# A layernorm stage between two layers: factors of two batches in one pass, and eight token buffers in place of four

### What is the reference?

```python
def _layernorm(x, axis=-1, eps=1e-05):
    m = jnp.mean(x, axis=axis, keepdims=True)
    v = jnp.var(x, axis=axis, keepdims=True)
    return (x - m) / jnp.sqrt(v + eps)

def _rmsnorm(x, w, eps=1e-06):
    return x * jax.lax.rsqrt(jnp.mean(x * x, axis=-1, keepdims=True) + eps) * w
...
    x = x + _L0_ffn_ref(_layernorm(x, axis=-1), ...)
    x = x + _L0_attn_b_ref(_layernorm(x, axis=-1), L0_attn_b_norm_w, ...)
    # inside _L0_attn_b_ref(x, norm_w, Win, ...):
    res = x
    h = _rmsnorm(x, norm_w)
    u = h @ Win + b_in
...
```

### What does the change do?

The ten GpSimd instructions are made once for two batches (PAIR = 2), on 128x2x4 values in place of 128x4, after the statistics of both are in. VectorE's order becomes the statistics of batches 2k and 2k+1, and then the normalising of batches 2k-2 and 2k-1. The token buffers, and with them the statistics, means and factors, are eight in place of four (XS). The buffers of h, of hT and the PSUM sets stay as they are.

```diff
--- before.py
+++ after.py
@@ -1192,7 +1192,7 @@
     ident = c["ident"]
     groups = NTOK // SEQ
     primed = []
-    XS, SETS = 4, 4
+    XS, SETS, PAIR = 8, 4, 2
     with ExitStack() as ctx:
         def sb(name, shape, dt=F32):
             return ctx.enter_context(nc.sbuf_tensor(f"n_{name}", shape, dt))
@@ -1209,10 +1209,10 @@
         stats = sb("stats", [P, XS, TILES, 6])
         mv = sb("mv", [P, XS, TILES, 2])
         scale = sb("scale", [P, XS, TILES])
-        veps = sb("veps", [P, TILES])
-        rstd = sb("rstd", [P, TILES])
-        square = sb("square", [P, TILES])
-        lowered = sb("lowered", [P, TILES])
+        veps = sb("veps", [P, PAIR, TILES])
+        rstd = sb("rstd", [P, PAIR, TILES])
+        square = sb("square", [P, PAIR, TILES])
+        lowered = sb("lowered", [P, PAIR, TILES])
         ps = ctx.enter_context(nc.psum_tensor("n_ps", [P, 2 * SETS, 512], F32))
         weights_in = sem("weights_in")
         x_loaded = [sem(f"x_loaded{u}") for u in range(XS)]
@@ -1247,20 +1247,22 @@
                 ins.then_inc(chain, 1)
                 pool.wait_ge(chain, START + done[0])
 
-            for g in range(groups):
-                mean, var = mv[:, g % XS, :, 0], mv[:, g % XS, :, 1]
-                pool.wait_ge(mv_ready, START + g + 1)
-                link(pool.tensor_scalar(veps[:, :], var, LN_EPS, None, ALU.add))
-                link(pool.tensor_tensor(rstd[:, :], veps[:, :], c["power"][:, :], ALU.pow))
-                link(pool.tensor_tensor(square[:, :], var, rstd[:, :], ALU.mult))
-                link(pool.tensor_tensor(square[:, :], square[:, :], rstd[:, :], ALU.mult))
-                link(pool.tensor_scalar(square[:, :], square[:, :], EPS, None, ALU.add))
-                link(pool.tensor_tensor(scale[:, g % XS, :], square[:, :], c["power"][:, :], ALU.pow))
-                pool.tensor_tensor(scale[:, g % XS, :], scale[:, g % XS, :], rstd[:, :], ALU.mult)\
-                    .then_inc(scale_ready, 1)
-                link(pool.tensor_tensor(lowered[:, :], mean, rstd[:, :], ALU.mult))
-                pool.tensor_scalar(gain[:, g, :], rstd[:, :], 1.0, None, ALU.add)
-                link(pool.tensor_scalar(shift[:, g, :], lowered[:, :], -1.0, None, ALU.mult))
+            power = c["power"][:, :].unsqueeze(1).broadcast_to([P, PAIR, TILES])
+            for g in range(0, groups, PAIR):
+                of, now = slice(g % XS, g % XS + PAIR), slice(g, g + PAIR)
+                mean, var = mv[:, of, :, 0], mv[:, of, :, 1]
+                pool.wait_ge(mv_ready, START + g + PAIR)
+                link(pool.tensor_scalar(veps[:, :, :], var, LN_EPS, None, ALU.add))
+                link(pool.tensor_tensor(rstd[:, :, :], veps[:, :, :], power, ALU.pow))
+                link(pool.tensor_tensor(square[:, :, :], var, rstd[:, :, :], ALU.mult))
+                link(pool.tensor_tensor(square[:, :, :], square[:, :, :], rstd[:, :, :], ALU.mult))
+                link(pool.tensor_scalar(square[:, :, :], square[:, :, :], EPS, None, ALU.add))
+                link(pool.tensor_tensor(scale[:, of, :], square[:, :, :], power, ALU.pow))
+                pool.tensor_tensor(scale[:, of, :], scale[:, of, :], rstd[:, :, :], ALU.mult)\
+                    .then_inc(scale_ready, PAIR)
+                link(pool.tensor_tensor(lowered[:, :, :], mean, rstd[:, :, :], ALU.mult))
+                pool.tensor_scalar(gain[:, now, :], rstd[:, :, :], 1.0, None, ALU.add)
+                link(pool.tensor_scalar(shift[:, now, :], lowered[:, :, :], -1.0, None, ALU.mult))
 
         @block.tensor
         def _(pe):
@@ -1311,11 +1313,12 @@
                                              scale[:, g % XS, t:t + 1], ALU.subtract, ALU.mult)
                 last.then_inc(h_ready, 1)
 
-            for s in range(groups + 2):
+            for s in range(groups + PAIR):
                 if s < groups:
                     statistics(s)
-                if s >= 2:
-                    normalise(s - 2)
+                if s >= PAIR and s % PAIR == PAIR - 1:
+                    for g in range(s - 2 * PAIR + 1, s - PAIR + 1):
+                        normalise(g)
 
 
 def state_space(nc, c, hT_d, win, b_in, conv_w, conv_b, a_bd, at_bd, b_bd, b_col, c_col, yT_d):
```

### Where does the old version spend its time?

How to read it: one execution, slowest core, us unless ns; L and a number is a source line. 1 busy time by engine, 2 the same in 40 slices (tenths; PEclk the granted TensorE clock), 3 DMA queues, 4 the chain that set the end, 5 groups by cost and what they waited for, 6 DMA issues and landing times. The chain is left out here.

```text
span 3156.4 us, 54412 instructions
## 1 busy us (share of the span) xinstructions
PE 2827.4 (90%) x20256; PEld 2086.0 (66%) x20256; DVE 1754.0 (56%) x3600; ACT 1553.8 (49%) x2715; POOL 1659.9 (53%) x1998
## 2 busy tenths in 40 slices
PE   5999999999999999499997369999999689599998
PEld 2455555555555555389997358788887678489997
DVE  1557767767767767344443644656656447334443
ACT  3666666666666664145443254544445155245443
POOL 5556666666666661267775703030303047567775
PEclk9999999999999998699999589999999889699999
DMA  4741111111111101145442640514242178445442
GB/s 145 214 143 35 35 35 35 35 35 35 35 35 35 35 33 47 59 158 181 154 156 83 204 145 22 167 44 147 65 124 87 58 236 264 149 166 165 168 147 89
DMA packets 216871, 331.48 MB, mean 105 GB/s; under 512 B 37207, under 2 KB 125401, under 8 KB 215120
## 3 DMA queue, kind: packets, MB, share of 16 engines
q1 hardware_dynamic: 195920, 274.18, 28.6%
q0 software_dynamic: 16384, 45.99, 3.8%
q10 hardware_dynamic: 4352, 8.39, 0.8%
HBM read 206.70 MB, written 126.44 MB: 106 GB/s over the span
## 5 line engine op out<-in xcount | busy, mean ns | idle before, releaser
L397 POOL TENSOR_SCALAR a_e<-a_e 128x512 f32<-128x512 f32 x640 | 404.0, 631 | 114.5 <-ACT a_e L706 64.4
L706 ACT ACTIVATE a_e<-a_ps 128x512 f32<-128x512 f32 x640 | 330.2, 604 | 229.6 <-PE a_ps L498 229.0
L925 DVE TENSOR_TENSOR a_weight<-a_ps,keep 128x512 int32<-128x512 int32 x640 | 396.6, 682 | 83.0 <-PE a_ps L523 83.0
L1131 PE MATMUL e_ps<-e_w_halves,e_hT 128*128 128x256 f32 x3072 | 376.1, 284 | 0.0
L1131 PEld LDWEIGHTS e_ps<-e_w_halves,e_hT 128*128 128x128 f32 x3072 | 370.6, 192 | 0.2
L1116 PE MATMUL e_ps<-e_rowsT,e_w_halves 128*128 128x512 f32 x1536 | 360.4, 394 | 4.2 <-DVE e_rowsT L1164 4.2
L700 ACT ACTIVATE a_weight<-a_weight 128x2048 f32<-128x2048 f32 x160 | 305.4, 1909 | 106.2 <-DVE a_weight L925 106.2
L1151 ACT ACTIVATE e_ps<-e_ps,e_b 128x512 f32<-128x512 f32 x256 | 169.5, 662 | 372.9 <-PE e_ps L1116 359.7
L1116 PEld LDWEIGHTS e_ps<-e_rowsT,e_w_halves 128*128 128x128 f32 x1536 | 290.4, 191 | 64.6 <-issue 5.0
L1170 DVE TENSOR_TENSOR e_hT<-e_ps,e_hT 128x512 fp32r<-128x512 f32 x256 | 176.9, 691 | 214.8 <-ACT e_hT L1153 214.8
L1437 POOL TENSOR_TENSOR s_tbd<-s_qv,head_of 128x384 f32<-128x384 f32 (+1 forms) x48 | 47.6, 1022 | 470.7 <-ACT s_qv L1680 470.3
(11 more groups left out here) (244 smaller groups left out, 5482.3 us busy)
## 6 DMA issues: line engine op xcount, KB each, us to landing
e_w<-in_w SPq DMA_DIRECT2D x64, 1024.0 KB, 10.5
rows<-a_row SPq DMA_DIRECT2D x8, 4128.0 KB, 30.7
e_rows<-rows SPq DMA_DIRECT2D x32, 1032.0 KB, 5.1
s_hb<-hT SPq DMA_DIRECT2D x64, 512.0 KB, 4.1
yT<-s_yts SPq DMA_DIRECT2D x64, 256.0 KB, 2.4
o_yT<-yT SPq DMA_DIRECT2D x16, 1024.0 KB, 7.2
a_x<-in_x SPq DMA_DIRECT2D x16, 512.0 KB, 4.6
a_xres<-in_x SPq DMA_DIRECT2D x16, 512.0 KB, 4.3
```

The source lines that it names most:

```text
L397: pool.tensor_scalar(unit, unit, HIGH, LOW, ALU.min, ALU.max).then_inc(clip_step, 1)
L706: act.activation(e_ring[:, G % E_RING, r, :], ps[:, unit_no["E", n, g, r] % BANKS, :], ACT.Exp, scale=0.25).then_inc(exp_done, 1)
L925: dve.tensor_tensor(w_ring[:, G % W_RING, r, :].bitcast(I32), ps[:, unit_no["W", n, g, r] % BANKS, :].bitcast(I32), keep[:, KEEP[g % 5], : ...
L1131: last = pe.matmul(ps[:, 6 + t % 2, 0:D], hT[:, a, j, t * P:(t + 1) * P], w2_halves[:, b, j, :], start=((a, b, j) == terms[0]), stop=((a, ...
```

### How fast was the old version?

| what | value |
|---|---|
| time, median of 3 runs | 3153.87 us (3153.81 to 3155.76) |
| the profiled execution's own time | 3158.15 us |
| its span in the trace | 3156.4 us |
| granted TensorE clock, mean of the span | 0.939 |
| busy, whole span: PE, DVE, ACT, POOL | 90%, 56%, 49%, 53% |
| the stage settle in the span (first load's issue to the next stage's first instruction) | 1734.71 to 1823.36 us |

### Faster or slower?

Faster: a run takes 0.65% less time than it did.

| | before | after |
|---|---|---|
| time, median (runs) | 3154.82 us (4) | 3134.59 us (4) |
| lowest to highest | 3153.81 to 3156.44 | 3133.14 to 3136.47 |
| ratio after/before, 95% interval | | 0.9935 (0.9919 to 0.995) |
| span of the profiled execution | 3156.4 us | 3133.0 us |
| stage settle, first load's issue to the next stage's first instruction | 1734.71 to 1823.36: 88.65 us | 1735.21 to 1804.88: 69.67 us |

The kernel is 20.2 us faster, and the stage settle, the only place that the change touches, is 19.0 us shorter in the traces. What is left between the two figures is within the spread of single executions: the state-space stage, the same code in every kernel of this study, took 709 to 714 us in their traces.

A forecast was written before the change was run, and what follows sets the result against it. GpSimd's chain, 4.57 us per batch, was taken to bound the stage settle, with VectorE and transfers just behind. 16 x (4.57 - 3.2) = 22 us saved less about 5.5 given back left 16.5: 3137.4 us, range 3131.5 to 3143.5.

The forecast's parts named there:

- gave 5.5 us back: Stage settle: later first chain 2.4 us, delayed first factors 1.7, last pair normalised after its chain 1.4; together about 5.5 us.
- +2.4: Start of stage settle: the first chain starts one batch's statistics later, 2.4 us given back.
- +1.7 and +1.4: Stage settle: the chain's longer run delays the first factors 1.7 us; the last pair normalises two batches after its chain, 1.4 us.
- The count: Stage settle: sixteen turns of 4.57 us are 73 us; 16 x (4.57 - 3.2) = 22 us saved.
- The power: GpSimd's two powers per chain: 0.21 us per column, each about 1.9 us at 8 columns, chain 6.3 us per two batches.
- The prediction's other case: GpSimd's powers cost the same for 8 columns as for 4; VectorE and transfers hold near 3 us per batch, 3134 us.
- The transfers: Stage settle: 1.05 MB per batch at about 330 GB/s need 3.2 us, a limit just behind GpSimd's chain.
- The prediction's figure for VectorE: VectorE in stage settle: 31.00 us of work in 46 us, or ten batches, 3.1 us each, just behind GpSimd.
- The rival for the other side: Stage settle: eight buffers' loads crowd stores, hT comes free late, a pair takes 10 us, not 9.1; 3161 us; slower 0.02.

### Why was the prediction right, and which of its terms were off?

**What bounded the kernel before: right, and shown.** The prediction said that GpSimd's chain of ten dependent instructions, 4.57 us per batch, sets the pace of the stage between the two layers. With three of them (0.85 us) moved to the end of the stage, still one batch per chain, the turn fell to 3.71 us and the kernel from 3156.23 to 3143.0 us. With eight token buffers alone the turn stayed 4.56 us and the time was the same (ratio 1.0008, 0.9998 to 1.0018).

**The main cause of the 20.2 us.** One chain of 6.00 us serves two batches, where two chains of 4.57 us did: 3.14 us less per pair. From the start of the first chain to the start of the last, 68.5 us became 42.0. Most of it is not the powers. The four powers of two batches took 4.17 us (2 x 1.046 + 2 x 1.037), and the two wide ones take 3.33 us: 0.84 us less. The other 2.3 us per pair come from the small instructions and the steps between them, of which there are half as many and which cost nearly the same for 8 columns as for 4 (a multiply 202 and 199 ns).

**The sum, part by part.** The prediction took 16 turns x (4.57 - 3.2), 22 us, as saved and gave 5.5 us back. The traces have:

| part of the stage | before | after | difference | in the prediction |
|---|---|---|---|---|
| first load's issue to the first chain's start | 5.78 us | 9.19 us | +3.4 | +2.4 |
| from there to the last chain's start | 68.51 us | 41.95 us | -26.6 | -22 |
| from there to the end of the last normalising | 5.05 us | 7.67 us | +2.6 | +1.7 and +1.4 |
| from there to the next stage | 9.31 us | 10.86 us | +1.6 | not named |
| sum | 88.65 us | 69.67 us | -19.0 | -16.5 |

The saving was larger than forecast by 4.6 us, and what was given back larger by 2.1 us. The two errors point against each other, so the forecast for the stage is off by 2.5 us only; that part is luck.

The first chain starts later as it has to wait for the means of two batches. Of its 3.4 us, 0.7 seem to be of this one execution: in three other kernels with the pairing and eight token buffers the first chain starts 8.5 us after the first load's issue. The last chain's part is longer, as the factors are ready 5.0 us into a chain in place of 3.7 and two batches are then normalised. The tail is longer as ScalarE drains two batches behind the last chain and waits for stores there: with four store buffers in place of two the tail took 10.0 us, so the stores are 0.9 of the 1.6 us.

**The terms that were off.** Three of them made the saving too small.
- The count: 16 turns were taken, but between the first and the last chain's start lie 15 turns of 4.57 us before and 7 pairs after. By the prediction's own 3.2 us per batch, 6.4 per pair, that is 15 x 4.57 - 7 x 6.4 = 23.8 us in place of 22, so the count hid 1.8 us. The other 2.8 us are the pace, 3.0 us per batch measured where 3.2 were taken, and the next two terms led there.
- The power: all that a power of 4 columns costs over a multiply (0.85 us) was taken as work per column, which makes 1.9 us for 8 columns and a chain of 6.3 us. Measured were 1.66 us and a chain of 6.0 us. The prediction's other case, powers that cost the same at 8 columns as at 4 and a time of 3134 us, hit the time, but not by its condition: a power grew from 1.05 to 1.66 us. Powers of 4 to 32 columns go by 0.157 us per column above a fixed part, so a row at one width could not have split the two.
- The transfers: 1.05 MB per batch at about 330 GB/s were taken as 3.2 us that every batch needs. The rate was about right (311 and 312 GB/s at shares of 0.97 and 0.93 are 320 to 335 at full engines), but it was set against the wrong stretch. The transfers may take until the stage ends: 16.8 MB at 330 GB/s are 51 us of its 70. Eight buffers let the loads run ahead, with the engines 0.88 busy even from 0.8 to 9.8 us after the first load's issue, so the transfers were through their loads early and had room later (share 0.66). The stores became slower for it, from 3.5 to 4.4 us to landing, and ScalarE waited 21.0 us for them, but with four store buffers these waits vanished and the pair still took 6.0 us. Where the transfers had room (share 0.66) the pair took no less, so they were no limit of each turn.

The Trainium skill, page "DMA: Bandwidth & Descriptors", section Specifications, gives about 358 GB/s as what device memory grants one core. By that rate the 16.8 MB would be 47 us, an estimate. The trace agrees as far as stretches of 9 us go: from 1740 to 1749 us, before its first store is issued, the changed kernel moved 351 GB/s.

**What bounds the stage now.** VectorE and GpSimd are both full at 6.0 us per pair. VectorE is busy for 8.87 of 9 us; with three instructions taken out of GpSimd's chains, which made them 0.7 us shorter, a pair still took 5.99 us, and GpSimd waited 0.7 us per pair for VectorE. GpSimd's chains follow each other without a wait in the changed kernel; whether they alone would hold it at 6.0 us, with a faster VectorE, was not tested. The prediction's figure for VectorE, 31.00 us of work in ten batches of the stage before (3.1 us each), was near its real 3.0: two batches normalised in a row take 2.65 us, where one alone took 1.38, and the next instruction starts a little before the record of the one before it ends (at 1764.02, against 1761.46 + 2.65).

**The rival for the other side.** The prediction feared that eight early loads crowd the stores until hT's two buffers hold the stage at 10 us per pair. The crowding is there: a store took a median of 4.4 us to land in place of 3.5. While the loads ran, ScalarE with two store buffers was slower than VectorE. These are its third, eighth and thirteenth batch (start us, us, engine, line):

```profile
1758.88 1.27 ACT L1287 ACTIVATE n_hT<-n_ps,n_nw 128x512 f32<-128x512 f32 x2 [2.73 <-PE n_ps L1275]
...
1777.75 1.27 ACT L1287 ACTIVATE n_hT<-n_ps,n_nw 128x512 f32<-128x512 f32 x2 [4.03 <-DMA hT<-n_hT]
...
1788.57 1.27 ACT L1287 ACTIVATE n_hT<-n_ps,n_nw 128x512 f32<-128x512 f32 x2 [0.68 <-DMA hT<-n_hT]
```

From the third to the eighth it took 18.9 us for five batches, 7.5 us per pair, and from there to the thirteenth 10.8 us. TensorE still waited for VectorE alone (48.2 us in all), as PSUM has room for four batches, and VectorE's turn stayed at 6.0 us. So the rival had the crowding right. It left out that ScalarE may fall behind by some batches before anyone waits for it, and that the loads are through before that. A stage with more batches, in which the loads run on for longer, was not tested. The pairing alone fails in another way: with only four token buffers the pair took 8.67 us (ratio 0.9993), as VectorE waited 36.8 us for loads in all, of which 18.0 are the wait for the first.

### What carries over to other kernels?

When a chain of small dependent instructions sets the pace, count it in instructions first and in elements second: a multiply takes 199 ns for 4 columns and 202 for 8, so doing two batches at once halves that part, while a power grows from 1.05 to 1.66 us. Together 9.14 us per pair became 6.00. A grouped order holds buffers longer, so work out when a buffer comes free and add the load's time (3.9 us here) before grouping: each half of this change alone was worth nothing that the times show, and together they were worth 20 us. When turns are counted, count those between the first and the last, and price the start and the end by themselves. Set transfers against the whole stretch that they may use, not against one turn of it, and look for the second engine that sits just behind the first, as it caps the gain (here VectorE at 6.0 us per pair).

### What did the runs show of the hardware?

- A GpSimd tensor_tensor raised to a power took 0.82, 0.77, 1.01, 1.64, 2.90 and 5.43 us on 128 partitions x 1, 2, 4, 8, 16 and 32 columns; a multiply of the same shapes took 189 to 217 ns up to 16 columns. Below 4 columns a power does not get much cheaper.
- The Trainium skill, page "Perfetto Trace Analysis", section GPSIMD Engine Instruction, advises to time GpSimd by the spacing of starts, as its spans are unreliable. Here both ways agree for instructions that wait for the one before: the powers of 4 and 8 columns start 1.08 and 1.71 us before the instruction behind them, and their spans are 1.01 and 1.64 us, 0.07 us less each.
- In the changed kernel with shorter chains the first power of a chain took a mean of 1892 ns, and in the changed kernel 1665 ns, on the same shape. It starts 0.6 us after VectorE's normalising does there, and 1.2 us after it here. With one batch per chain and the same three instructions moved out, it took 1177 ns in place of 1046, and starts 0.2 us after the normalising in place of 1.2. The second power of a chain kept its length in all four kernels (1664 and 1037 ns). Running beside the normalising does not explain it alone, as in the changed kernel the first power does so for 1.4 us. The cause stays open.
